# Edge sums of a graph network: rows summed as a tree of steps with one wait a level

**Profile.** The page is one execution under the profiler, slowest core; times in us unless marked ns, Lnnn a source line. Parts: engine busy times, 40 slices in busy tenths (PEclk is TensorE's granted clock), DMA queues, the critical chain, the costliest instruction groups (busy, mean ns, idle before and its releaser), DMA issues. The chain is left out here.

```text
span 11426.8 us, 56804 instructions
## 1 busy us (share of the span) xinstructions
PE 1940.9 (17%) x9726; PEld 1618.5 (14%) x9726; DVE 4674.1 (41%) x19117; ACT 795.1 (7%) x2532; POOL 7228.2 (63%) x6881
## 2 busy tenths in 40 slices
PE   8744444444100510000000200000001100000000
PEld 7633333333100300000000100000001100000000
DVE  8865566656698322222221122222222333333335
ACT  0022222222000100000000000000000000000000
POOL 1566666666301267777776577777776677676766
PEclk7655555555555555555555555555555555555555
DMA  5244444444576011111111111111111122222221
GB/s 219 63 119 118 121 122 118 118 124 119 174 272 229 22 45 47 47 47 46 47 47 42 39 47 47 47 47 46 47 47 27 47 60 55 57 55 56 57 57 43
DMA packets 570118, 911.23 MB, mean 80 GB/s; under 512 B 333115, under 2 KB 347908, under 8 KB 544504
## 3 DMA queue, kind: packets, MB, share of 16 engines
q1 hardware_dynamic: 349944, 652.69, 17.0%
q0 software_dynamic: 219904, 255.88, 10.5%
HBM read 494.07 MB, written 414.02 MB: 79 GB/s over the span
## 5 line engine op out<-in xcount | busy, mean ns | idle before, releaser
L625 POOL DMA_INDIRECT arena_a<-table_c,decay x3136 | 3284.4, 1047 | 1378.2 <-issue 1051.1
L1366 DVE SCALAR_TENSOR_TENSOR arena_a<-arena_a,same_dst 128x64 f32<-128x64 f32 x3134 | 893.4, 285 | 3446.6 <-DVE arena_a L1366 2701.2
L575 POOL DMA_INDIRECT by_src<-arena_b,idx_blk x1568 | 1693.9, 1080 | 870.6 <-issue 444.2
L625 POOL DMA_INDIRECT arena_a<-table_at,decay x1568 | 1566.3, 999 | 668.2 <-issue 471.2
L833 PE MATMUL bank<-ident,chunk_end 128*64 128x128 f32 (+2 forms) x8 | 2.7, 442 | 4436.5 <-DVEq L941 4436.5
L1097 DVE SCALAR_TENSOR_TENSOR arena_b<-bank,arena_b 128x128 bf16<-128x128 f32 x1568 | 392.1, 285 | 608.7 <-remote 524.7
L833 PEld LDWEIGHTS bank<-ident,chunk_end 128*64 128x64 f32 (+2 forms) x8 | 1.4, 239 | 4437.0 <-DVEq L941 4437.0
L1084 DVE SCALAR_TENSOR_TENSOR arena_a<-arena_a,same_dst 128x64 f32<-128x64 f32 x1567 | 441.8, 282 | 300.5 <-remote 121.7
L1086 DVE SCALAR_TENSOR_TENSOR arena_b<-arena_a,src_f,before 128x128 bf16<-128x128 f32 x1568 | 550.7, 351 | 0.0
L819 PE MATMUL bank<-hrows,arena_a 98*128 98x128 f32 x1568 | 405.4, 440 | 710.6 <-DVE arena_b L1097 621.4
L819 PE MATMUL bank<-hrows 98*128 98x128 f32 x1568 | 401.8, 438 | 712.5 <-DVE arena_b L1097 599.4
(11 more groups left out here) (270 smaller groups left out, 4450.9 us busy)
## 6 DMA issues: line engine op xcount, KB each, us to landing
arena_a<-ids_rows SPq DMA_DIRECT2D x98, 1024.0 KB
states_src<-arena_a SPq DMA_DIRECT2D x98, 1024.0 KB
states_c<-arena_a SPq DMA_DIRECT2D x196, 512.0 KB
hrows<-by_src SPq DMA_DIRECT2D x98, 776.0 KB, 6.1
states_at<-arena_a SPq DMA_DIRECT2D x98, 576.0 KB
x_at_start<-arena_a SPq DMA_DIRECT2D x7, 7168.0 KB, 49.4
arena_a<-x_at_start SPq DMA_DIRECT2D x98, 512.0 KB
arena_a<-table_c,decay POOLq DMA_INDIRECT x3136
```

Source lines behind the costliest of these rows:

```text
L575: pool.indirect_dma_start(out=by_src, out_offset=AT(ap=idx_blk[r][:, k:k + 1], axis=0), in_=rows[r][:, k, :], in_offset=None)\
L625: pool.indirect_dma_start(out=gb[r][:, k * w:(k + 1) * w], out_offset=None, in_=table[g], in_offset=AT(ap=src_i[:, n * J + k:n * J + k + 1 ...
L1366: ins = v.scalar_tensor_tensor(out=st[h][:, k * D:(k + 1) * D], in0=old, scalar=same_dst[:, e:e + 1], in1=gb[r][:, k * D:(k + 1) * D], op0 ...
```

**Old kernel.**

| | before |
|---|---|
| median time of 3 runs | 11427.52 us (11426.66 to 11437.96) |
| the profiled execution's own time | 11428.6 us |
| its span | 11426.8 us |
| POOL busy | 7228.2 us (63%) |
| DVE busy | 4674.1 us (41%) |
| PE busy | 1940.9 us (17%) |
| ACT busy | 795.1 us (7%) |
| gathers of the convolutions (L625, table_c), first and last start | 4041.7 to 8620.6 us |
| gathers of the attention (L625, table_at), first and last start | 8975.2 to 11208.4 us |
| scatters of the first pass (L575), first and last start | 514.9 to 2990.3 us |
| DVE idle before the convolutions' sums (L1366), 4900 to 6500 us | 887.0 us until its own previous sum (819 times), 38.6 us until a gather (2 times) |
| POOL idle before the gathers of the attention, until the last sums of a block (L1520) | 169.2 us (17 times) |

**Computes.**

```python
def gcn_conv(x, edge_index, W, b, n):            # twice, 64 -> 64
    src, dst = edges and one self loop per node
    norm = dinv[src] * dinv[dst]                 # dinv = 1 / sqrt(degree)
    return segment_sum((x @ W)[src] * norm[:, None], dst, n) + b

# attention, H = 4 heads of 16
h = (x @ W_node).reshape(n, H, HD)
attn = leaky_relu(a_src_node[src] + a_dst_node[dst] + edge_attr @ W_edge)
attn_max = zeros((n, H)).at[dst].max(attn)
attn = exp(attn - attn_max[dst])
attn_sum = zeros((n, H)).at[dst].add(attn)
attn = attn / (attn_sum[dst] + 1e-8)
out = zeros((n, H, HD)).at[dst].add(h[src] * attn[:, :, None])

# the whole: x [12500, 64] f32, 200,000 edges sorted by dst
x = layernorm(x + segment_sum(exp(-edge_weight)[:, None] * x[dst], src))
x = layernorm(x + mlp(segment sum, max and mean of edge_attr_32 over src))
x = layernorm(x + relu(gcn_conv(relu(gcn_conv(x, ...)), ...)))
x = layernorm(x + layernorm(out + h) * gamma + beta)
```

**Patch.** In both convolution passes and in the attention pass a helper, `sums_of`, sums the 16 rows of a block. It first sums pairs, and joins the carried state to row 0; then, for spans of 2, 4 and 8, it adds the last state of every lower group to each state of the upper group beside it, multiplied by the product of the flags from the upper group's start. One wait stands before each level. The products for spans 2, 4 and 8 are made once before the first convolution, in digit arrays that are free by then; before, only those for the half of 8 were. In the attention pass the steps of the next block's scores are set around the levels. In the ranking, ScalarE signals once a block and not 16 times that the rows are scaled, and DVE signals its selections once per group of four (Q = 4), waits for them before the next group and before the positions, and has four scratch tiles in place of two for them.

```diff
--- before.py
+++ after.py
@@ -253,14 +253,14 @@
 
 
         cut = carve(arena_b, [("onehot", 2 * J * (LOW + HIGH) // 2), *((f"rows{r}", J * TW) for r in range(R)),
-                              ("junk", 2 * P), ("hi0", J * P // 2), ("hi1", J * P // 2)])
+                              ("junk", (2 + Q) * P // 2), ("hi0", J * P // 2), ("hi1", J * P // 2)])
         oh = cut["onehot"].bitcast(bf16)
         oh_hi = [oh[:, h * J * (LOW + HIGH):][:, :J * HIGH].rearrange("p (g n t) -> p g n t", n=HIGH, t=Q)
                  for h in range(2)]
         oh_lo = [oh[:, h * J * (LOW + HIGH) + J * HIGH:][:, :J * LOW].rearrange("p (g n t) -> p g n t", n=LOW, t=Q)
                  for h in range(2)]
         rows = [cut[f"rows{r}"].rearrange("p (j f) -> p j f", f=TW) for r in range(R)]
-        junk = [cut["junk"].bitcast(bf16)[:, q * P:(q + 1) * P] for q in range(4)]
+        junk = [cut["junk"].bitcast(bf16)[:, q * P:(q + 1) * P] for q in range(2 + Q)]
         hi_in = [cut[f"hi{h}"].bitcast(bf16)[0:HIGH, :] for h in range(2)]
 
         early = carve(arena_a, [("zeros", J * D), ("ih", Q * HIGH // 2), ("il", Q * LOW // 2),
@@ -302,7 +302,8 @@
         st = [late[f"st{h}"] for h in range(2)]
         gb = [late[f"g{r}"] for r in range(R)]
         msk = [late[f"msk{h}"] for h in range(2)]
-        half_same = digits["dst", "hi"][:, :].bitcast(f32)[:, 0:NBLK * J // 2].rearrange("p (n k) -> p n k", k=J // 2)
+        run = {2 ** level: digits[o, w][:, :].bitcast(f32)[:, 0:NBLK * J // 2].rearrange("p (n k) -> p n k", k=J // 2)
+               for level, (o, w) in ((1, ("dst", "hi")), (2, ("dst", "lo")), (3, ("src", "hi")))}
         a16 = [late[f"a16_{h}"] for h in range(2)]
         a16t = [late[f"a16t{h}"] for h in range(2)]
 
@@ -570,7 +571,7 @@
                 r = n % R
                 pool.wait_ge(s("rows_ready"), n + 1)
                 pool.wait_ge(s(f"a32_in{r}"), (n // R + 1) * 16)
-                pool.wait_ge(s("scaled"), (n + 1) * J)
+                pool.wait_ge(s("scaled"), n + 1)
                 for k in range(J):
                     pool.indirect_dma_start(out=by_src, out_offset=AT(ap=idx_blk[r][:, k:k + 1], axis=0),
                                             in_=rows[r][:, k, :], in_offset=None)\
@@ -724,8 +725,8 @@
                     t = n * J + k
                     if k % Q == 0:
                         act.wait_ge(s("v_tiles"), t + Q)
-                    act.activation(rows[n % R][:, k, 0:D], xb[n % 2][:, k, :], ACT.Copy, scale=decay[:, t:t + 1])\
-                       .then_inc(s("scaled"), 1)
+                    ins = act.activation(rows[n % R][:, k, 0:D], xb[n % 2][:, k, :], ACT.Copy, scale=decay[:, t:t + 1])
+                ins.then_inc(s("scaled"), 1)
 
             act.wait_ge(s("degree_ready"), 1)
             act.activation(dinv[:, :], degree[:, :], ACT.Sqrt).then_inc(s("dinv_root"), 1)
@@ -813,7 +814,7 @@
                 pe.wait_ge(s("hi_t_ready"), n + 1)
                 for q in range(J // Q):
                     if n:
-                        pe.wait_ge(s("selected"), (n - 1) * J + (q + 1) * Q)
+                        pe.wait_ge(s("selected"), (n - 1) * (J // Q) + q + 1)
                     for k in range(q * Q, (q + 1) * Q):
                         at = slice(k * P, (k + 1) * P)
                         last = pe.matmul(p_cnt[q][:, k % Q * P:(k % Q + 1) * P], hi_t[h][:, at], snap[h][:, at],
@@ -1092,17 +1093,19 @@
             def stage_b(n, q):
 
                 v.wait_ge(s("counted"), n * (J // Q) + q + 1)
-                h = n % 2
+                h, group = n % 2, n * (J // Q) + q
+                if group:
+                    v.wait_ge(s("selected"), group)
                 for k in range(q * Q, (q + 1) * Q):
-                    v.scalar_tensor_tensor(out=junk[2 + k % 2], in0=p_cnt[q][:, k % Q * P:(k % Q + 1) * P],
-                                           scalar=1.0, in1=one(oh_lo[h], k), op0=ALU.mult, op1=ALU.mult,
-                                           accum_out=sel_blk[:, h, k:k + 1]).then_inc(s("selected"), 1)
-                    if k % 2:
-                        v.wait_ge(s("selected"), n * J + k + 1)
+                    chosen = v.scalar_tensor_tensor(out=junk[2 + k % Q], in0=p_cnt[q][:, k % Q * P:(k % Q + 1) * P],
+                                                    scalar=1.0, in1=one(oh_lo[h], k), op0=ALU.mult, op1=ALU.mult,
+                                                    accum_out=sel_blk[:, h, k:k + 1])
+                chosen.then_inc(s("selected"), 1)
 
             def positions(n):
 
                 h, r, at = n % 2, n % R, slice(n * J, (n + 1) * J)
+                v.wait_ge(s("selected"), (n + 1) * (J // Q))
                 if n >= R:
                     v.wait_ge(*scattered(n))
                 v.tensor_copy(rows[r][:, :, TW - 1:TW], bc(src_f[:, at], 1))
@@ -1114,7 +1117,7 @@
                     v.wait_ge(s(f"xs_in{n % 2}"), (n // 2 + 1) * 16)
                     v.wait_ge(s(f"ids_in{n % 2}"), (n // 2 + 1) * 16)
                     if n >= 2:
-                        v.wait_ge(s("scaled"), (n - 1) * J)
+                        v.wait_ge(s("scaled"), n - 1)
                         v.wait_ge(s("rows_ready"), n - 1)
                 for q in range(J // Q):
                     if n < NBLK:
@@ -1344,9 +1347,40 @@
             take("c1", len(PARTS) - 1, by_dinv)
             tell("table")
 
+            joins = [0]
+
+            def sums_of(n, raw, carried, made, scored=None):
+
+                def join(k, old, scalar, first):
+                    return v.scalar_tensor_tensor(out=made[:, k, :], in0=old, scalar=scalar, in1=raw[:, k, :] if first else made[:, k, :],
+                                                  op0=ALU.mult, op1=ALU.add)
+
+                def joined(ins):
+                    joins[0] += 1
+                    ins.then_inc(s("joined"), 1)
+
+                e = n * J
+                joined(join(0, carried, same_dst[:, e:e + 1], True))
+                for k in range(3, J, 2):
+                    join(k, raw[:, k - 1, :], same_dst[:, e + k:e + k + 1], True)
+                if scored:
+                    score_step(scored, 1)
+                v.wait_ge(s("joined"), joins[0])
+                joined(join(1, made[:, 0, :], same_dst[:, e + 1:e + 2], True))
+                if scored:
+                    score_step(scored, 2)
+                for span, product in run.items():
+                    v.wait_ge(s("joined"), joins[0])
+                    for k in range(J):
+                        if k // span % 2:
+                            last = join(k, made[:, k // span * span - 1, :],
+                                        product[:, n, k // (2 * span) * span + k % span:][:, 0:1], k % span == 0)
+                    if 2 * span < J:
+                        joined(last)
+                last.then_inc(s("state"), 1)
+
             def conv(g):
                 link(v.memset(chunk_end[:, :], 0.0))
-                chained = upto(g, "chain")
                 for n in range(NBLK):
                     h, r = n % 2, n % R
                     if n >= 2:
@@ -1354,24 +1388,9 @@
                     if n:
                         v.wait_ge(s("state"), upto(g, "state") + n)
                     v.wait_ge(s(f"gathered{r}"), upto(g, f"gathered{r}") + (n // R + 1) * (16 * J))
-                    for k in range(J):
-                        if k:
-                            old = st[h][:, (k - 1) * D:k * D]
-                            v.wait_ge(s("chain"), chained)
-                        elif n == 0:
-                            old = chunk_end[:, 0:D]
-                        else:
-                            old = st[1 - h][:, (J - 1) * D:J * D]
-                        e = n * J + k
-                        ins = v.scalar_tensor_tensor(out=st[h][:, k * D:(k + 1) * D], in0=old,
-                                                     scalar=same_dst[:, e:e + 1],
-                                                     in1=gb[r][:, k * D:(k + 1) * D], op0=ALU.mult, op1=ALU.add)
-                        if k < J - 1:
-                            ins.then_inc(s("chain"), 1)
-                            chained += 1
-                        else:
-                            ins.then_inc(s("state"), 1)
-                assert chained == upto(g, "chain") + ADDED["chain"]
+                    sums_of(n, gb[r][:, 0:J * D].rearrange("p (j w) -> p j w", w=D),
+                            st[1 - h][:, (J - 1) * D:J * D] if n else chunk_end[:, 0:D],
+                            st[h][:, 0:J * D].rearrange("p (j w) -> p j w", w=D))
                 chunk_ends(g, D)
                 tell("chunk_end")
                 v.wait_ge(s("end_t"), upto(g, "end_t") + 1)
@@ -1391,9 +1410,12 @@
                 link(v.tensor_tensor(rows3, gathered(D, p), rows3, ALU.add))
                 link(v.tensor_tensor(rows3, rows3, per_node(dinv, p, D), ALU.mult))
 
```

(58 more changed lines are left out.)

**After the run.** Change in run time: +0.77%.

The changed kernel takes 11522.09 us (median of 8 runs, 11502.01 to 11531.25) against 11428.0 us of the kernel before on the same chip: 1.0077 times as long, with a 95% interval of 1.0066 to 1.0088. The forecast was 10880 us.

What follows compares the result with a forecast made beforehand. The prediction took DVE as the convolutions' bound, POOL close behind. From 11428 us it took 370 (convolutions), 130 (attention) and 50 (ranking), and added 10 for additional flag products: 10888, stated as 10880 us, range 10700 to 11080.

Steps and rivals of the forecast that it cites:

- DVE is the bound in the convolutions.: Both convolution passes: DVE's waits for its own previous sum set the 22.4 us block, with POOL close behind.
- POOL alone needs 16 x 1.25 = 20.0 us a block.: Gathers, convolutions and attention: POOL's own pace; the changed convolutions become bound by it at about 20.5 us a block.
- The 370 us that the forecast took off: Both convolution passes: 1.9 us less for each of 196 blocks, as POOL becomes the bound.
- 33 sums and five waits are 14 us.: DVE's convolution block after the change: 33 sums at 0.21 us are 7 us, five waits up to 7 more.
- most of the 169 us of POOL's waits goes, 130 us less: Attention pass: fewer DVE waits remove most of the 169 us POOL is held on the last sums, saving 130 us.
- Ranking: 50 us less.: Ranking: POOL waits 419 us for positions from DVE; fewer DVE waits for its own selections were allowed 50 us.
- The way to slower that was named: Convolutions: each of 33 sums lengthens POOL by 0.15 us, 25 us a block, about 11930 us; chance of slower 0.03.

**Why the prediction was wrong.**

The time ended 94 us over the kernel before, where some 540 us less was forecast. No gain came because the gathers of the convolutions already went at a pace that DVE does not set, 1.40 us each over the long run, so a shorter chain had nothing to give. A loss came because the tree has twice as many DVE instructions, and with these DVE falls behind and makes POOL stop: 64 us in the two convolutions.

**"DVE is the bound in the convolutions."** This is the step that failed. It was read from waits: DVE waited for its own previous sum 1.1 us at nearly every step, 887 us in 1600, and for gathers hardly at all. But with half of the sums left out the kernel took 11383.24 us against 11383.61, and DVE then idled 20 us in every block while a block still took 22.4 us. With 16 sums but 8 waits it was the same, 11387.1 us. With 8 sums and 12 gathers a block in place of 16 a block took 16.8 us, 12 x 1.40, and the kernel 10311.1 us against 11394.83 of the kernel before on that chip. So the wait of a sum for the sum before did not set the pace: with 16 sums a block the signals came 1.1 us late, with 8 at once, and the gathers took as long either way.

**"POOL alone needs 16 x 1.25 = 20.0 us a block."** 1.25 us is what POOL keeps up for a while: about the first 180 gathers of each convolution, eleven blocks, in the kernel before and with half of the sums alike, and all others went at 22.4 us a block on average. After the change POOL issues 80 gathers at 1.25 us and then stops for 12.2 us: 80 x 1.25 + 12.2 = 112, and 80 x 1.40 is 112 too. The least that any run took for 1568 gathers of a convolution is therefore the 2166 us that they took before, not 2000. The 370 us that the forecast took off for them were not there.

**"33 sums and five waits are 14 us."** In DVE's slow stretches a level of 8 sums of the tree took up to 11.2 us from start to start, 1.40 us for each sum, waited for or not; only once POOL has stood still for some time does DVE go through blocks in 7 us each, for two or three of them. At that speed 33 sums need more than a block's time of 22.4 us: DVE falls behind, POOL finds its four buffers full and stops. In the first convolution that was 22 stops and 239 us. Most of it only makes up for the faster issue between the stops; 37 us were lost, and 27 in the second. Compared gather by gather, some 20 us of either loss are there by the 16th block: POOL had its first stop after 96 gathers, where the kernel before kept 1.25 us up for 180. From the 20th to the 80th block the changed kernel lost only 7 to 9 us more, 0.1 us a block. Two runs show that it is the number of instructions: 32 sums with all 16 waits in place took 2205 us for the pass and 11460.15 against 11383.61 us for the kernel, while a tree cut to 16 sums with three waits took 2166 us and 1.0005 times the kernel before (0.9993 to 1.0017). With the chain put back in the convolutions alone, the changed kernel was at 1.0003 times the kernel before (0.9993 to 1.0012), with the tree there at 1.0077 (1.0066 to 1.0088). The two ratios are from different chips. Their difference puts the trees of the convolutions at some 80 us, the two passes in the traces at 64; either is most of the 94. The rest of the change, a faster ranking and a slower attention, nearly cancels: with it alone the ratio was 1.0003, and in the traces of the result the two come to 37 us more.

**Attention: "most of the 169 us of POOL's waits goes, 130 us less".** It went up. POOL's waits for the last sums rose from 169.2 to 290.7 us and the pass from 2233 to 2292 us; on another chip, with the convolutions put back, it took 2264 us where three kernels with the attention pass of before took 2235 to 2245. The step of the forecast that failed is that POOL without those waits would go at 1.25 us: its 1568 gathers took 2166 us in a convolution even where DVE never held them up. If the same pace holds here, which was not tried, at most some 67 us were to be had, an estimate (2233 - 2166). DVE's instructions of a block go from 33 to 43. That these ten are what costs the time is argued from the convolutions; the pass wasn't tried alone.

**Ranking: 50 us less.** It was 22 us in the two traces of the result, and about 40 between the run with the convolutions put back and three with the ranking of before, so the size was not far off. DVE's idle before its selections fell by 506 us, and all of it came back before its other instructions, 287 us of it behind the new wait ahead of the positions: DVE's other waits grew by as much as those before the selections shrank.

**The way to slower that was named** (every sum lengthens POOL's instruction by 0.15 us) wasn't the one: POOL's gather instruction became shorter, 953 against 1047 ns. In the kernel before it was long (1.10 us) just where POOL went at 1.40 us, and 0.94 us where it went at 1.25.

The trace of before held two warnings. The first is what POOL waited for in the convolutions: for the table, and for nothing that DVE does. Had DVE been the bound for 98 blocks, a faster POOL would have found its four buffers full:

```profile
L625 POOL DMA_INDIRECT arena_a<-table_c,decay x3136 | 3284.4, 1047 | 1378.2 <-issue 1051.1 <-DMA table_c<-hrows 327.1
```

The second is the start of the pass. In the ninth block DVE's sums already came 1.40 us apart, while POOL issued every 1.25 us and went on so for some 30 us; then it slowed without having waited for anything that the profile shows:

```profile
4234.72 0.29 DVE L1366 SCALAR_TENSOR_TENSOR arena_a<-arena_a,same_dst 128x64 f32<-128x64 f32 x1 [1.11 <-DVE arena_a L1366]
...
4265.30 0.94 POOL L625 DMA_INDIRECT arena_a<-table_c,decay  x1 [0.30 <-issue]
4267.06 1.24 POOL L625 DMA_INDIRECT arena_a<-table_c,decay  x1 [0.82 <-issue]
```

What stays open is why a gather takes 1.40 us over the long run, and what the gathers and DVE's signals share. Every time given here is of an execution that was being recorded, so the runs do not tell whether the recording has a part in it. The Trainium skill, SBUF — State Buffer, "Who interferes with whom", says that a DVE instruction with two SBUF inputs contends with a GpSimd instruction that reads SBUF. Here the sums themselves keep their 0.28 us and run 0.2 us apart beside POOL's instructions; the time passes between the end of a sum and its signal (the last sum of a burst ended at 4387.0 us after the change, its signal arrived at 4394.4), so this rule doesn't explain it. The Trainium skill, VectorE: DVE Perf Modes, "The DRAIN you can't avoid", says that a semaphore after each of eight copies cost nothing over one after the last. For the kernel's time the runs agree: 16 or 8 waits on 16 sums gave 11383.61 and 11387.1 us, though DVE was not the bound there. On DVE itself they do not: eight sums that each waited for the one before took 2.53 us, eight with no wait between them 1.66 us.

**What to carry to other kernels.**

Where two engines run in the same period, halve the work of one in an experiment before redesigning it: a wait of DVE for itself need not be what the time goes by. And look at what the other engine waits for: one that runs ahead into a few buffers and never waits for them to come free is not held up. Beside a steady stream of indirect DMAs from POOL, count DVE's instructions and not its waits: up to one a gather they were free here; at two a gather they held POOL up and cost 27 to 43 us a pass, more than half of it in the first 20 blocks. A tree that trades 16 dependent steps for 33 sums in five levels pays only where a wait is what costs.

**What the runs showed of the hardware.**

- Indirect gathers of 128 rows of 256 bytes, from one POOL queue, went at 1.25 us each for about the first 180 and then at 1.40 us on average: 22.4 us for 16 with 16, 8 and 16 paired sums of DVE beside them, 16.8 us for 12. The DMA engines were busy for 18% of that time in the kernel before. Left to itself within a block, POOL took the difference in a few steps of 2.10 us rather than evenly.
- With 16 or more DVE instructions a block beside them, the signal of a DVE instruction came late, by up to 1.40 us for each DVE instruction since the one before it that had signalled: 1.1 us behind a single sum, 2.3 us behind two, 9.5 us behind a burst of eight. With 8 a block it came at once: eight sums, each waiting for the one before, took 2.5 us. After POOL had stood still for 12 us, DVE did some 80 to 90 instructions at full speed, beside POOL, until its signals came late again.
- The slow steps were mostly multiples of 0.70 us: sums 0.70, 1.40, 2.10 and 2.80 us apart, gathers 1.40 and 2.10 us apart.
